# Turning the normalised rows of six groups on VectorE instead of TensorE

### What is the reference?

```python
def layernorm(x, eps=1e-05):
    m, v = mean(x, axis=-1), var(x, axis=-1)
    return (x - m) / sqrt(v + eps)

def layer(h, w_self, w_neigh):
    return relu(h @ w_self.T + (A @ h) @ w_neigh.T)      # A = adj as float

x1 = layernorm(x + (x + A @ x))
h = layer(x1, w_self_0, w_neigh_0)
out = layernorm(x1 + layer(h, w_self_1, w_neigh_1))
```

### What does the change do?

For groups 2 to 7 the four transposes on TensorE and ScalarE's copy of their result from PSUM to `turned` are left out. VectorE writes `turned` itself, with 16 block transposes a group: each takes one 32x32 block of all four tiles (32 partitions, 4 x 32 elements). They stand after VectorE's cast of chunk 2, and for group 7 between normalising and the two looks. Groups 0 and 1 stay as they were.

```diff
+C_TURN_DVE = 2
...
+TURNED_BY_PE = 2
+BLOCK = 32
...
             def copy_x1t(s):
 
-                act.wait_ge(x1_turned, s + 1)
-                nc.scalar.activation(turned[:], ps[:, MA, :], ACT.Copy).then_inc(x1t_ready, 1)
+                if s < TURNED_BY_PE:
+                    act.wait_ge(x1_turned, s + 1)
+                    nc.scalar.activation(turned[:], ps[:, MA, :], ACT.Copy).then_inc(x1t_ready, 1)
...
             def neighbour_product0(s):
 
                 pe.wait_ge(x1t_ready, s + 1)
+                if s >= TURNED_BY_PE:
+                    pe.wait_ge(rt_copied, s)
...
-                    if s and c == C_TURN:
+                    if 0 < s <= TURNED_BY_PE and c == C_TURN:
                         turn_x1(s - 1)
...
-            for b in ready[:4]:
-                pass2_block(*b)
-            turn_x1(GROUPS - 1)
-            for b in ready[4:6]:
+            for b in ready[:6]:
                 pass2_block(*b)
             neighbour_product0(GROUPS - 1)
...
+            def turn_blocks(s):
+
+                dve.wait_ge(x1_ready, s + 1)
+                dve.wait_ge(rt_done, s)
+                into = turned[:].rearrange("p (t i) -> p t i", t=GT)
+                for a in range(0, P, BLOCK):
+                    for b in range(0, P, BLOCK):
+                        ins = nc.vector.transpose(into[b:b + BLOCK, :, a:a + BLOCK],
+                                                  rows[a:a + BLOCK, s * GT:(s + 1) * GT, b:b + BLOCK])
+                ins.then_inc(x1t_ready, 1)
...
                         normalize(s - 1)
+                    if s > TURNED_BY_PE and c == C_TURN_DVE:
+                        turn_blocks(s - 1)
...
             normalize(GROUPS - 1)
+            turn_blocks(GROUPS - 1)
             for _ in range(2):
                 look()
```

### What did one profiled run look like?

How to read it: one execution, slowest core, us unless ns; L and a number is a source line. 1 busy time by engine, 2 the same in 40 slices (tenths; PEclk the granted TensorE clock), 3 DMA queues, 4 the chain that set the end, 5 groups by cost and what they waited for, 6 DMA issues and landing times.

```text
span 395.9 us, 6977 instructions
## 1 busy us (share of the span) xinstructions
PE 372.4 (94%) x2776; PEld 277.7 (70%) x2776; DVE 236.5 (60%) x694; ACT 113.7 (29%) x173; POOL 0.9 (0%) x8
## 2 busy tenths in 40 slices
PE   0596999999999999999999999999999999999994
PEld 0385777776676676877754664455888888888884
DVE  4756345353531633336374547846359999999975
ACT  3664545427153162352501320014101000001000
POOL 0000000000000000000000000000000000000000
PEclk9999999999999999999999999999999999999998
DMA  7999999999899689795600000002130000000001
GB/s 292 426 413 420 421 421 421 423 413 383 328 338 399 272 328 413 281 376 217 245 14 14 2 0 0 2 0 68 41 108 26 2 28 28 27 2 28 27 28 31
DMA packets 13424, 76.28 MB, mean 193 GB/s; under 512 B 1488, under 2 KB 2512, under 8 KB 4944
## 3 DMA queue, kind: packets, MB, share of 16 engines
q1 hardware_dynamic: 11664, 73.41, 46.4%
q10 hardware_dynamic: 1728, 2.43, 1.7%
HBM read 71.63 MB, written 4.19 MB: 192 GB/s over the span
## 4 chain that ended last, share of the span: by engine, by line
PE 88%; DMA 7%; DVE 3%; SPq 1%; ACT 1%; issue 0%
PE ps L529 28%; PE ps L597 27%; PE ps L492 24%; DMA a<-in_adj_t 7%; PE ps L546 4%; PE ps L513 2%; PE ps L520 2%; PE ps L504 1%; PE ps L619 1%; DVE a L714 1%; SPq L268 0%; SPq L266 0%; DVE gparts L764 0%; DVE rows L905 0%; ACT gparts L364 0%
## 5 line engine op out<-in xcount | busy, mean ns | idle before, releaser
L492 PE MATMUL ps<-xparts,a 128*128 128x256 f16 x1024 | 122.3, 277 | 6.6 <-DVE a L714 3.9
L492 PEld LDWEIGHTS ps<-xparts,a 128*128 128x128 fp8e4 x1024 | 100.8, 99 | 28.9 <-DVE a L714 4.7
L529 PE MATMUL ps<-a,gparts 128*128 128x512 fp8e4 x512 | 116.4, 379 | 0.0
L597 PE MATMUL ps<-stage,a 128*128 128x256 f16 x992 | 109.1, 273 | 0.3 <-DVE rows L905 0.3
L597 PEld LDWEIGHTS ps<-stage,a 128*128 128x128 fp8e4 x992 | 97.0, 98 | 12.1 <-DVE rows L905 0.6
L529 PEld LDWEIGHTS ps<-a,gparts 128*128 128x128 f16 x512 | 50.0, 98 | 56.4 <-issue 2.9
L343 ACT ACTIVATE a<-stage 128x1024 fp8e4<-128x1024 int32 x42 | 43.5, 1051 | 21.2 <-DMA stage<-in_adj_t 21.1
L905 DVE SCALAR_TENSOR_TENSOR rows<-ps,inv,rows 128x128 f32<-128x128 f32 x124 | 43.1, 348 | 7.5 <-PE ps L597 7.4
L714 DVE CAST a<-stage 128x1024 fp8e4<-128x1024 int32 x42 | 28.2, 687 | 16.2 <-DMA stage<-in_adj_t 16.0
L451 ACT ACTIVATE std<-mv,cols 128x1 f32<-128x1 f32 x32 | 9.5, 297 | 97.0 <-DVE mv L918 97.0
L705 DVE TENSOR_TENSOR stage<-stage,a 128x2048 uint32<-128x2048 uint32 x14 | 31.9, 2278 | 0.2
(11 more groups left out here) (72 smaller groups left out, 207.7 us busy)
## 6 DMA issues: line engine op xcount, KB each, us to landing
stage<-in_adj_t SPq DMA_DIRECT2D x42, 1024.0 KB, 9.4
a<-in_adj_t SPq DMA_DIRECT2D x22, 1024.0 KB, 10.6
rows<-in_x SPq DMA_DIRECT2D x4, 512.0 KB, 5.8
x_dram<-rows ACTq DMA_DIRECT2D x8, 256.0 KB, 3.9
xparts<-x_dram SPq DMA_DIRECT2D x2, 1024.0 KB, 5.0
out<-rows SPq DMA_DIRECT2D x7, 256.0 KB, 2.0
out<-rows SPq DMA_DIRECT2D x4, 64.0 KB, 1.9
w1t_sb<-in_w_t ACTq DMA_DIRECT2D x1, 128.0 KB, 6.9
```

Of the source, the lines that this page charges most:

```text
L492: mm = pe.matmul(sums1(s)[:, t, :], a8[:, s, j, t * P:(t + 1) * P], xparts[:, j, :], start=(j == by_dve[0] and c == 0 and t % 2 == 0), sto ...
L529: mm = pe.matmul(ps[:, acc_bank(g), :], gparts[:, j, part * D:(part + 1) * D], a8[:, g, j, :], start=(first and j == jg * GT and part == 0 ...
L597: mm = pe.matmul(ps[:, P3_BANKS[t % 4], part * 2 * D:(part + 1) * 2 * D], a8[:, t // GT, j, (t % GT) * P:(t % GT + 1) * P], g1parts[:, j, ...
```

### How long did it take before?

| what | value |
|---|---|
| median of 3 runs | 397.96 us (397.61 to 397.98) |
| the profiled execution's own time | 397.72 us |
| its span in the profile | 395.9 us |
| TensorE matmuls busy | 372.4 us (94%) |
| VectorE busy | 236.5 us (60%) |
| ScalarE busy | 113.7 us (29%) |
| TensorE's transposes (L504), 32 | 4.9 us busy, 276 ns each |
| ScalarE's copy of the turned rows (L356), 8 | 4.8 us busy, 598 ns each |
| VectorE's split of the product (L764), 8 | 6.0 us busy, 750 ns each |
| TensorE busy from 131 to 156 us of the span | 25.00 of 25.00 us |
| TensorE busy from 179 to 262 us of the span | 83.00 of 83.00 us |

### What was expected?

The prediction took TensorE to bound the kernel where the change acts: 3.3 us lost to stalls in groups 6 and 7, less 2.6 gained from transposes left out, 0.7 us more, gave 398.7 us, range 396.6 to 402.5.

### Faster or slower?

Slower: a run takes 1.7% more time than it did.

| | median | lowest to highest | executions |
|---|---|---|---|
| kernel before | 397.97 us | 397.43 to 398.28 | 6 |
| changed kernel | 404.92 us | 403.08 to 405.48 | 6 |

The ratio is 1.0167, 95% interval 1.0151 to 1.0184: the change makes the kernel 1.7% slower. The profiled execution of the changed kernel took 405.28 us (span 403.5), that of before 397.72 (span 395.9).

What follows compares the result with a forecast made beforehand.

Steps and rivals of the forecast that it cites:

- the waits in groups 6 and 7: TensorE stalls about 1.5 us before group 6's neighbour product and about 1.8 us before group 7's self product.
- What the change removes: On TensorE, four transposes a group no longer issued: 0.43 us a group, 2.6 us for six groups.
- The step of the block transposes: On VectorE, about 0.26 us from start to start, read from normalising; 16 instructions make about 4.2 us a group.
- At 0.30 us: Case of a slower VectorE step: groups 2 to 5 stall too, 0.4 us each, and the kernel ends near 402.
- it just fits: Groups 2 to 5: turning ends at 140.1, TensorE wants the product at 140.3, so no stall.
- the prediction's own sums: TensorE stalls in groups 6 and 7, 3.3 us lost, against 2.6 gained: 0.7 us more.

### Why was the prediction wrong?

The prediction was 398.7 us, between 396.6 and 402.5, with the kernel most likely a little slower; the change took it from 397.97 to 404.92 us. The direction was right, and so were the places of the waits in groups 6 and 7. The cost of one block transpose was not, and by it groups 2 to 5, said to lose nothing, lost too; and the sum had no term for TensorE's clock.

**The main cause.** VectorE needs 5.04 us to turn a group, and TensorE, which had next to no idle time there (one wait of 0.42 us, in both kernels), waits for it: for the turned rows in groups 2 to 6 (0.5 us in each of groups 2 to 5, 2.23 in group 6), and in group 7 for the split of the product, that stands behind the turning and two looks (2.43 us). Along TensorE, in the profiled executions, groups 2 to 5 lost 1.3 us, group 6 2.1 and group 7 2.6, net of the transposes left out, and the lower clock behind group 7's wait another 1.4. With the looks put behind that split the kernel took 401.43 us, and with group 6 given back to TensorE besides, 398.63. With eight transposes over 128 partitions in place of the 16 blocks, which leave out the exchange of blocks between partition ranges and take only 1.7 us a group, it took 394.84 us, against 398.19 for the kernel before.

**What the change removes: right.** Four transposes were taken as 0.43 us of TensorE's time, 2.6 us for six groups. With the wide transposes, where TensorE waits for neither turned rows nor split, groups 6 and 7 were 0.44 us shorter each and the span 2.7 us shorter than before.

**The step of the block transposes: the step that failed.** The step is the distance from the start of one instruction to the start of the next. The prediction took "a step of about 0.26 us", from VectorE's normalising instructions, and 4.2 us for 16. They step by 0.316 us and take 5.04. The length was near what could be read (0.302 us; the normalising instruction is 0.34); what was carried over wrongly is that the normalising instructions overlap and the block transposes do not: 0.302 us long, 0.316 from start to start. It is not the transposing that prevents it: block copies are 0.218 us long and step by 0.231, whereas transposes over 128 partitions are 0.27 long and step by 0.20, copies over 128 partitions 0.218 and 0.134. By the Trainium skill, VectorE: DVE Perf Modes, section "Two Vector instructions with no wait between them", an instruction starts only when all earlier ones have finished if an input or the output begins in another range of 32 partitions than the last one read or written in the same memory. The traces agree: the block loop changes the output's range at every instruction, and none of the 96 overlaps (96 x 0.302 us are the 29.0 us that they keep VectorE busy); the runs did not separate that change from the width of 32, so which of the two it is stays open. At 0.30 us the prediction itself came near 402, and its range ended at 402.5: it had priced the miss, but not one of this size.

**Groups 2 to 5: "it just fits" was false by that step.** The turning was to be done 0.2 us before TensorE wants the rows. Instead each group had a wait of 0.5 us and lost 0.3 us net, where 0.43 was to be gained: 3.0 us over four groups. A margin of 0.2 us under an estimated 4.2 was no margin.

**Groups 6 and 7: right in place, too small.** Waits of 1.5 and 1.8 us were forecast. Measured along TensorE, with the 0.43 us of the transposes added back, they cost 2.5 and 3.05, of which 0.24 in group 7 are the lower clock. Put 0.316 into the prediction's own sums and they give 0.64 us for each of groups 2 to 5, 2.4 and 2.7; less 2.6, the kernel ends at 403.0 us, outside the range given. The two executions with a mean clock of 0.999 took 403.08 and 403.41 us.

**A term that was missing: the clock.** The other four took 404.91 to 405.48 us. In the profiled one the granted clock was 0.53 from 219 to 222 us, right behind the wait of 2.43 us, and 24 matmuls took 6.62 us that had taken 5.18. With 0.24 us more on the self product ahead of them that is 1.7 us, and the median lies among these four, 1.7 us above the two. All four have a mean clock of 0.996 or less, but only one of them has a trace, and its mean holds a second low stretch at 34 us that cost no more than 0.2; so that the stretch behind group 7's wait lost its clock in the other three is argued and not shown. In the same execution the wait of 2.23 us in group 6 was followed by a clock of 1.00, and so was, with the turning added to the old kernel and its result unused, a wait of 2.22 us at group 7's place. What decides is open.

**What VectorE's time costs by itself.** The turned rows being late is only part of it: with TensorE's transposes kept and VectorE's block transposes added into a buffer that nobody reads, the kernel took 402.66 us, against 397.83 for the kernel before. The cast behind the turning was 1.62 us late for TensorE in group 6, and the split 2.22 us late in group 7. The prediction saw the second and left out the first, which in the changed kernel hides behind the wait for the turned rows: a fix that brings the rows in time but leaves VectorE its 5 us would meet it.

### What carries over to other kernels?

- VectorE was 60% busy, and still had no room where the work was put: in groups 2 to 5 4.4 us were free between a cast and the moment TensorE would want the product, in group 6 2.7, and 16 small instructions took 5.04. Look for the gap at the place, not at the share, and count what stands behind the new work in the same queue too.
- Take the cost of a row of small instructions from rows that use the same partition ranges in the same pattern, with the distance between starts, not from wider ones of the same depth. 32x32 blocks that change range pay the whole length each time: 0.302 + 0.014 us here.
- Where a fit depends on a step that no row shows, price a miss of a fifth: here 0.056 us a step is 0.9 us a group, and moves the forecast from 398.7 to 403.0 us.

### What did the runs show of the hardware?

- Length and distance of VectorE instructions, 128 float32 to a partition, SBUF to SBUF: block transposes 0.302 and 0.316 us, block copies 0.218 and 0.231; over 128 partitions, transposes 0.268 and 0.20, copies 0.218 and 0.134. A copy is as long on 32 partitions as on 128, a transpose 0.034 us longer on 32. In blocks of 32 the output's partition range changed at every instruction as well.
- In the profiled execution of the changed kernel a wait of TensorE of 2.43 us was followed by about 3 us at a granted clock of 0.53, and one of 2.14 us by 0.64 over 3 us; one of 2.23 us in the same execution, and one of 2.22 us in the kernel with the unused turning, were followed by 1.00. The mean clock of the changed kernel's executions went from 0.999 to 0.988 with the time from 403.1 to 405.5 us.
